# Probs-by-values matmuls between a step's scores and its transposed scores, with the output bank's copy ahead of both exponentials

### What does this kernel compute?

```python
x = x + tanh(g_xattn[0]) * cross_attention_0(layernorm(x), ctx, ctx, mask)
x = x + tanh(g_ffn[0])   * ffn_0(layernorm(x))   # rmsnorm, self-attention, rmsnorm, 8 SwiGLU experts, top 2
x = x + tanh(g_xattn[1]) * cross_attention_1(layernorm(x), ctx, ctx)
x = x + tanh(g_ffn[1])   * ffn_1(layernorm(x))   # 8 low-rank GELU experts, top 2
```

```python
attn = softmax(einsum('bnlh,bnph->bnlp', q, k) / sqrt(16), axis=-1)
out = einsum('bnlp,bnph->bnlh', attn, v)
```

### What does the change do?

In TensorE's program the block W is issued ahead of A instead of behind it. In ScalarE's program the copy C of steps 17, 25 and 33 is issued ahead of X0 and X1 instead of between them. Nothing else is touched.

```diff
@@ TensorE, attention() @@
                 if i in WARM_STEPS[layer]:
                     keep_clock(WARM_STEPS[layer][i], SPARE_BANK)
-                if 0 <= i - LAG < SCORE_STEPS:
-                    score_again(layer, i - LAG)
                 for pair in range(PAIRS):
                     for kt in range(NT):
                         if PV_AT[pair][kt] == i:
                             weigh(layer, pair, kt)
+                if 0 <= i - LAG < SCORE_STEPS:
+                    score_again(layer, i - LAG)
                 for kind, k, _ in during[layer].get(i, ()):
@@ ScalarE, attention() @@
                         start_max(act, layer, 0)
+                if i in O_COPY_AT[:NG - 1]:
+                    copy_out(layer, O_COPY_AT.index(i))
                 if 0 <= e < SCORE_STEPS:
                     pair, kt = e // NT, e % NT
...
                         act.activation(probs[:, slot, side, :], ps[:, E_BANK[SIDES * e + side], :], ACT.Exp,
                                        scale=SCALE).then_inc(exped, 1)
-                        if side == 0 and i in O_COPY_AT[:NG - 1]:
-                            copy_out(layer, O_COPY_AT.index(i))
```

### What does the profiler show before the change?

One profiled execution on the slowest core, in us unless ns is written; L12 is line 12 of the kernel. 1 busy time (PEld: TensorE's weight loads), 2 busy tenths in 40 slices (PEclk: granted clock), 3 DMA queues, 4 the chain that ended last, 5 costly groups with the idle time before them and its releaser, 6 DMA issues.

```text
span 413.0 us, 7279 instructions; the slowest of 8 cores (411.0 to 413.0 us)
## 1 busy us (share of the span) xinstructions
PE 394.2 (95%) x2710; PEld 268.5 (65%) x2710; DVE 287.0 (69%) x548; ACT 204.7 (50%) x383; POOL 136.8 (33%) x155
## 2 busy tenths in 40 slices
PE   3999999999999999899999999999999999999997
PEld 3655443486644335778888888888898553334876
DVE  4586997246889942679776777777766889962546
ACT  2524888724188886545333242332211448886252
POOL 2501445004144404255464463645220117310002
PEclk9999999999999999999999999999999999999999
DMA  6294400402530002910042140300213400000001
GB/s 192 71 197 137 131 3 4 153 8 87 188 88 27 3 3 71 310 77 3 0 154 106 48 152 19 135 2 0 102 61 100 154 2 5 4 3 0 2 0 52
DMA packets 10918, 29.47 MB, mean 71 GB/s; under 512 B 1764, under 2 KB 2660, under 8 KB 9860
## 3 DMA queue, kind: packets, MB, share of 16 engines
q1 hardware_dynamic: 9496, 25.31, 19.1%
q10 hardware_dynamic: 1388, 3.70, 3.1%
HBM read 18.52 MB, written 0.52 MB: 46 GB/s over the span
## 4 chain that ended last, share of the span: by engine, by line
PE 86%; DVE 5%; ACT 4%; issue 2%; DMA 1%; ACTq 0%; POOL 0%; SPq 0%; DVEq 0%; POOLq 0%
PE ps L964 21%; PE ps L944 12%; PE ps L981 11%; PE ps L896 8%; PE ps L866 7%; PE ps L902 5%; PE ps L709 4%; PE ps L850 3%; DVE neg_max L1400 2%; ACT probs L1183 2%; PE ps L739 2%; PE ps L750 1%; PE ps L922 1%; PE ps L1011 1%; PE ps L721 1%
## 5 line engine op out<-in xcount | busy, mean ns | idle before, releaser
L1400 DVE TENSOR_REDUCE neg_max<-ps 128x1 f32<-128x512 f32 x192 | 122.0, 686 | 18.7 <-PE ps L866 9.6
L1183 ACT ACTIVATE probs<-ps 128x512 f32<-128x512 f32 x192 | 103.9, 598 | 27.8 <-PE ps L896 27.2
L944 PE MATMUL ps<-probs,v_aug 128*32 128x256 f32 x768 | 61.3, 391 | 2.1 <-ACT w_raw L1139 1.1
L1219 ACT ACTIVATE o_t<-ps 128x512 f32<-128x512 f32 x32 | 19.1, 597 | 81.3 <-PE ps L964 81.3
L964 PE MATMUL ps<-x_part,stacks 128*128 128x512 f32 x192 | 46.6, 392 | 0.0
L964 PE MATMUL ps<-x_part,odd_space 128*128 128x512 f32 x192 | 46.5, 391 | 0.0
L896 PE MATMUL ps<-stacks 50*128 50x512 f32 (+1 forms) x192 | 44.9, 461 | 1.3 <-ACT probs L1183 1.3
L594 POOL CAST max_parts<-neg_max 128x8 fp32r<-128x8 f32 x24 | 4.5, 190 | 112.3 <-DVE neg_max L1400 112.3
L964 PEld LDWEIGHTS ps<-x_part,stacks 128*128 128x128 f32 x192 | 35.1, 188 | 7.2 <-ACT x_part L1084 0.2
L964 PEld LDWEIGHTS ps<-x_part,odd_space 128*128 128x128 f32 x192 | 35.1, 188 | 6.7
L902 PE MATMUL ps<-consts 128*128 128x128 f32 x218 | 32.1, 290 | 6.4 <-DMA consts<-in_consts 6.4
(11 more groups left out here) (175 smaller groups left out, 589.3 us busy)
## 6 DMA issues: line engine op xcount, KB each, us to landing
stacks<-qk_part SPq DMA_DIRECT2D x68, 128.0 KB, 2.9
probs<-in_exp_w SPq DMA_DIRECT2D x5, 1536.0 KB, 8.5
raw<-in_exp_w SPq DMA_DIRECT2D x2, 1536.0 KB, 9.0
w_raw<-in_att_w ACTq DMA_DIRECT2D x6, 256.0 KB, 2.7
raw<-in_exp_w ACTq DMA_DIRECT2D x1, 1536.0 KB, 7.1
raw<-in_lora_w SPq DMA_DIRECT2D x2, 512.0 KB, 4.3
w_raw<-in_att_w SPq DMA_DIRECT2D x3, 256.0 KB, 7.2
wo<-in_att_w SPq DMA_DIRECT2D x3, 256.0 KB, 3.5
```

The costliest lines, as they stand in the source:

```text
L944: last = pe.matmul(ps[at:at + VW, PV_BANK, cols], v_aug[:, kt, SIDES * pair + side, :], probs[:, (NT * pair + kt) % PROBS, side, QH * half ...
L1183: act.activation(probs[:, slot, side, :], ps[:, E_BANK[SIDES * e + side], :], ACT.Exp, scale=SCALE).then_inc(exped, 1)
L1219: act.activation(silu[:, f % 2, :], ps_g[:, f % 2, :], ACT.Silu).then_inc(silu_made, 1)
L1400: dve.tensor_reduce(neg_max[:, pair % 2, side, t:t + 1], ps[:, M_BANK[SIDES * i + side], :], AX.X, ALU.max, negate=True).then_inc(maxed, 1)
```

### How fast was the old version?

| | |
|---|---|
| time, three runs | 414.47, 414.79, 414.93 us; median 414.79 |
| the profiled execution | 414.93 us, its span on the slowest core 413.0 us |
| spans of the eight cores | 411.0 to 413.0 us |
| granted TensorE clock | 1.0 of full speed on every core |
| busy: TensorE, its weight loads | 394.2 us (95%), 268.5 us (65%) |
| busy: VectorE, ScalarE, POOL | 287.0 (69%), 204.7 (50%), 136.8 us (33%) |
| A (L896) | 192 matmuls, mean 461 ns |
| W (L944) | 768 matmuls, mean 391 ns |
| S (L866) | 144 matmuls, mean 491 ns |
| exponentials (L1183) | 192, mean 598 ns |

### Faster or slower?

Change in run time: -0.49%.

The changed kernel takes **412.71 us** (median of five runs, 412.52 to 413.03) against 414.79 before; the ratio is 0.9951, interval 0.9936 to 0.9965. Forecast were 413.0 us and a gain of 1.8; measured is 2.1.

The account below looks back on a forecast made before the run. TensorE was taken as the bound, VectorE and ScalarE close behind. Late starts and shorter stretches gave layers of -0.34, -0.26 and -1.23, sum -1.83 us: from the median 414.79 to 413.0 us, range 411.3 to 415.6.

Parts of the forecast that it names:

- Plain step 1.24, step to tile 0 1.33, step with N 1.44: TensorE time from one transposed-score pair to the next: 1.24 us normally, 1.33 ending at key tile 0, 1.44 with maxima's transpose.
- unknown x: TensorE's gap from the maxima's transpose to the probs-by-values block, shown by no row: taken as 0.21 us, ends 0.12 and 0.43.
- rival 4: Gap from the maxima's transpose to probs-by-values lies at an end: 0.43 gives 416.3 us, 0.12 gives 411.7; chance 0.07.
- rival 3: Transposed scores don't wait at key tile 0, every such step is 1.23 us: 411.5 us in all; chance 0.10.
- Hand-over 0.65 and 0.74: From the first exponential's start on ScalarE to the transposed scores it releases: 0.65 us at later key tiles, 0.74 at tile 0.
- rival 1: The exponential's hand-over to the transposed scores costs 0.74 us at every tile: 2.2 us in all, 415.2; chance 0.17.
- The pair with C, 5.63: Pair of heads (four steps) with an output-bank copy, for which the next probs-by-values block waits: 5.63 us, against 5.25 without.
- The late start: Fourth transposed-score pair of each layer: 0.66 us later in the first, 0.90 later in the second, 0.05 earlier in the third.
- What the second edit buys: ScalarE's output-bank copy ahead of the exponentials: left behind the first, it and the next probs-by-values block start some 0.5 us later.
- VectorE hidden by little: Banks for the scores behind the maxima's transpose are free by 1.37 us, scores come at 1.44: VectorE hidden by 0.07.
- rival 2: Slower: scores come too early for their banks; if in all steps, these are 1.33 and 1.54 us, total 417.4; chance 0.13.
- The landed maxima, costed at nothing: Maxima's copy ends 3.4 us before transposed scores needing it; room stays about the same; otherwise their transfer is late next.

Follow-up runs that it names:

- the early wait: The changed kernel with the wait for the landed maxima put ahead of W of the same step instead of between W and A: ratio to before 0.9925, 411.67 us.

### Why was the prediction right, and where it was off?

The sign, the size and the range held: 413.0 forecast, 412.71 measured. By its steps:

- *Plain step 1.24, step to tile 0 1.33, step with N 1.44.* Measured 1.24 to 1.25, 1.34 and 1.44. The unknown x was 0.21, as taken from the nearest row; rival 4 is out, and so is rival 3, as A waits at tile 0. The gain of 0.2 over N is where the forecast had it, but it doesn't need W ahead of A, which the forecast didn't ask.
- *Hand-over 0.65 and 0.74.* Both found again in the changed trace, so rival 1 is out; and the early wait shows that the 0.09 between them is the second wait's. The rule of the Trainium skill (Perfetto Trace Analysis, Identifying Dependency Chains) on extra waiting instructions agrees with that experiment.
- *The pair with C, 5.63.* Too long: 59.23 to 64.79 is 5.56 in the changed trace. C started 1.69 after the A of tile 0 and not 1.75, ran 0.57 and released W after 0.72. Six such pairs make up 0.4 us.
- *The late start.* 0.90 and -0.05 were 0.92 and -0.11. The first layer's 0.66 was mis-sized, 0.86: the first W waits there for ScalarE's copy of the gated bias (39.58, 0.38 long) out of the bank that W writes, and starts at 40.11, 0.63 behind S instead of 0.43. I had looked for that wait in the second layer and not in the first.
- *The tail, 14.39.* Measured 14.42.
- *What the second edit buys.* It was put at "some 0.5" of a wait per copy, and that was too small. It was 0.85 a copy in the steady part and 0.74 in the tail, and beyond that the clock: without the edit the kernel is at 1.0429. The prediction had no term for the clock, since no row of before has it below 1.0; for the change as a whole it wasn't needed.
- *VectorE hidden by little.* It stayed hidden: S has a mean duration of 403 ns, so rival 2 is out. In the kernels that took another 0.1 from the steps it isn't what comes late in the traces either.
- *The landed maxima, costed at nothing.* Right for the change: in the steady part of the third layer they landed 1.0 to 1.35 us ahead of each A of tile 0, and 1.0 to 1.33 us ahead in the kernel before, so the room did stay about the same. The prediction named their transfer as what would be late next, and in the kernels with the early wait it was.

The errors of the first layer's start (+0.2), of nine pairs without C (5.27 and not 5.25, +0.2) and of the tails (+0.1) went against those of the pairs with C (-0.4) and of the first layer's steady part (another -0.1). That the sum came within 0.1 us of the 1.94 in the traces is in part luck. Against the medians it is 0.25 us off (1.83, 2.08).

### What carries over to other kernels?

When two blocks on TensorE swap places, write the order as a ring and look at who follows whom: blocks of one tile shape side by side hand over faster than blocks of different shapes, and a small transpose should stand where it doesn't part two alike. A reordering that looks like one of waiting may owe its gain to that, and may then be had without its costs. A copy that frees a bank belongs where its producer has just finished and its queue has nothing urgent; check the first step of a stage by itself, as other work may still hold the bank. And keep each instruction on a tight loop to one wait where the other can be waited for earlier, but look when the other is fulfilled: waited for too early, it is the late one.

### What did the runs show of the hardware that was not expected?

With half of the change, and with it waits of 1.1 to 1.3 us on TensorE three times a layer, cores lost the granted clock: in the profiled execution seven of eight had a mean clock of 0.976 to 0.996, the slowest with a stretch of 12 us at 1.2 GHz, while a core with the same waits kept 2.4 GHz throughout (416.5 against up to 426.1 us). On the core that kept the clock the waits cost 7.4 us (1.08, 1.08 and 1.32 long in each layer, against 0.23, 0.23 and 0.57 in the changed kernel); the slowest core took 10 more. That the waits are what cost the clock is read from the two coming together in this kernel's executions; no run separates them. And a second wait ahead of a weight load, long fulfilled, costs 0.09 us when the first is the one that is late: 0.74 against 0.65.
